# The clearing writes of the first stage, given out by ScalarE's queue one a step

## The edit

The clears are no longer issued by SyncE in three groups (16 behind the last weight load, 8 and 8 between the down-projection loads). ScalarE issues clear `i * 24 + f - 1` in step f of dense block i, behind the cast of the step before: clears 0 to 22 in steps 1 to 23 of block 0, clears 23 to 31 in steps 0 to 8 of block 1. The wait for the zeroed source moves with them to ScalarE.

```diff
 # SyncE
-            def clear(at):
-                if first:
-                    for n in at:
-                        sp.dma_start(xs[n * ZERO_ROWS * P:(n + 1) * ZERO_ROWS * P, :]
-                                     .rearrange("(p r) n -> p (r n)", r=ZERO_ROWS), nought)\
-                            .then_inc(zeroed, 16)
...
-            if first:
-                sp.wait_ge(nought_set, 1)
...
-            NZERO = SLOTS // (ZERO_ROWS * P)
-            clear(range(NZERO // 2))
             for c in range(NDOWN):
                 load_down(c)
-                if c % 2 == 1 and c < 4:
-                    clear(range(NZERO // 2 + (c // 2) * NZERO // 4, NZERO // 2 + (c // 2 + 1) * NZERO // 4))
...
 # ScalarE
+            def clear(n):
+                if first and 0 <= n < NZERO:
+                    if n == 0:
+                        act.wait_ge(nought_set, 1)
+                    act.dma_start(xs[n * ZERO_ROWS * P:(n + 1) * ZERO_ROWS * P, :]
+                                  .rearrange("(p r) n -> p (r n)", r=ZERO_ROWS), nought).then_inc(zeroed, 16)
+
             def dense(i):
                 b, nxt = blocks[i], i + 1 if i + 1 < NB else None
                 for f in range(FT):
                     silu(b, f)
                     if f >= 1:
                         high(b, f - 1)
+                    clear(i * FT + f - 1)
```

More of the change, by code:

```diff
@@ L390, in wait_low @@
                 eng.wait_ge(h_lo_done, dve_lows(i, f))
+        NZERO = SLOTS // (ZERO_ROWS * P)
         def down_of(i, f):
@@ L608, in _ @@
             pool.wait_ge(idx_ready, 1)
-            pool.wait_ge(zeroed, 16 * (SLOTS // (ZERO_ROWS * P)))
+            pool.wait_ge(zeroed, 16 * NZERO)
             for k in range(RT):
```

## The program it belongs to

```python
x = x + 0.5 * ffn(layernorm(x), gate_weight, gate_up_proj, down_proj)
x = x + attn(layernorm(x), ...)
x = x + 0.5 * ffn(layernorm(x), gate_weight, gate_up_proj, down_proj)

def ffn(x, ...):                      # 32 experts, inner size 96
    probs = softmax(x @ gate_weight.T)
    top_vals, top_idx = top_k(probs, 8)
    # keep the leading experts up to a share of 0.8, renormalise: combine[token, expert]
    for w_gu, w_d, ce in experts:
        g, u = split(x @ w_gu.T, 2)
        out += (silu(g) * u) @ w_d.T * ce[:, None]
```

## Baseline

| quantity | value |
|---|---|
| median of 3 runs | 2338.07 us (2336.48 to 2338.55) |
| the profiled execution: time, span | 2336.32 us, 2334.5 us |
| busy over the span: TensorE, VectorE, ScalarE, GpSimd | 87%, 70%, 51%, 34% |
| issue of the 32 clears, all on SyncE's queue | from 101.52 to 144.07 us |
| TensorE busy in 100 to 120, 120 to 140, 140 to 160 us | 19.85, 13.32, 12.39 us |
| TensorE granted clock in the same three stretches | 1.00, 0.74, 0.84 |
| DMA share in the same three stretches | 0.91, 1.03, 0.73 |
| DMA share in 80 to 100 us | 0.32 |

### Its profile

One profiled execution on the slowest core, in us unless ns is written; L12 is line 12 of the kernel. 1 busy time (PEld: TensorE's weight loads), 2 busy tenths in 40 slices (PEclk: granted clock), 3 DMA queues, 4 the chain that ended last, 5 costly groups with the idle time before them and its releaser, 6 DMA issues. The chain is left out here.

```text
span 2334.5 us, 45078 instructions
## 1 busy us (share of the span) xinstructions
PE 2022.9 (87%) x15568; PEld 1340.4 (57%) x15568; DVE 1633.0 (70%) x3673; ACT 1182.6 (51%) x2232; POOL 797.5 (34%) x645
## 2 busy tenths in 40 slices
PE   6979998889997884799989998845899999889998
PEld 3636665555554552577767777634465665555655
DVE  6756676667874773688888888733568666666885
ACT  3533334653322773788888888721342333554322
POOL 3434760006651442222233223211231763003661
PEclk9979999999998996899999999968899999999999
DMA  3470107992211446111111111033020113995120
GB/s 127 166 281 24 56 31 165 211 204 67 60 47 50 152 164 236 50 42 43 50 43 41 41 46 32 10 117 120 29 63 25 40 48 83 215 211 132 52 66 25
DMA packets 249555, 213.83 MB, mean 92 GB/s; under 512 B 154252, under 2 KB 213204, under 8 KB 249392
## 3 DMA queue, kind: packets, MB, share of 16 engines
q1 hardware_dynamic: 230960, 190.60, 28.6%
q0 software_dynamic: 18432, 21.07, 3.2%
HBM read 93.99 MB, written 113.34 MB: 89 GB/s over the span
## 5 line engine op out<-in xcount | busy, mean ns | idle before, releaser
L828 PE MATMUL ffn_gu<-ffn_x_hi,w_cut 128*128 128x512 bf16 x1920 | 617.7, 384 | 5.6 <-ACT ffn_sg L658 3.1
L658 ACT ACTIVATE ffn_sg<-ffn_gu 128x512 f32<-128x512 f32 x240 | 143.1, 597 | 540.9 <-PE ffn_gu L828 540.8
L1852 ACT ACTIVATE scan_arena<-scan_ps 128x512 bf16<-128x512 f32 (+4 forms) x640 | 329.4, 579 | 78.1 <-PE scan_ps L1923 50.5
L828 PE MATMUL ffn_gu<-ffn_x_lo,w_cut 128*128 128x512 bf16 x960 | 368.5, 384 | 0.0
L574 POOL DMA_INDIRECT ffn_arena<-ys,ffn_r_idx x192 | 206.1, 1073 | 458.0 <-DMA ys<-ffn_slot_temps 367.0
L866 PE MATMUL ffn_out<-w_cut,ffn_h_hi 128*128 128x256 bf16 x1920 | 330.8, 274 | 23.0 <-DVE ffn_h_lo L1167 22.4
L1152 DVE TENSOR_TENSOR ffn_su<-ffn_sg,ffn_gu 128x512 f32<-128x512 f32 x240 | 164.8, 687 | 223.8 <-PE ffn_gu L828 207.2
L828 PEld LDWEIGHTS ffn_gu<-ffn_x_hi,w_cut 128*128 128x128 bf16 x1920 | 191.2, 100 | 213.9 <-issue 14.6
L866 PE MATMUL ffn_out<-w_cut,ffn_h_lo 128*128 128x256 bf16 x960 | 263.3, 274 | 0.0
L1923 PE MATMUL scan_ps<-scan_arena 128*128 128x128 bf16 x2688 | 238.7, 220 | 13.5 <-ACT scan_arena L1852 9.5
L866 PEld LDWEIGHTS ffn_out<-w_cut,ffn_h_hi 128*128 128x128 bf16 x1920 | 187.0, 98 | 99.3 <-DVE ffn_h_lo L1167 19.1
(11 more groups left out here) (255 smaller groups left out, 3830.2 us busy)
## 6 DMA issues: line engine op xcount, KB each, us to landing
ys<-ffn_slot_temps SPq DMA_DIRECT2D x128, 256.0 KB, 3.2
xs<-ffn_arena SPq DMA_DIRECT2D x32, 512.0 KB, 8.8
cols<-qkv_cols SPq DMA_DIRECT2D x8, 1536.0 KB, 5.3
ffn_slot_temps<-ffn_w_dram SPq DMA_DIRECT2D x12, 768.0 KB, 4.8
rows<-qkv_rows SPq DMA_DIRECT2D x8, 1036.0 KB, 8.3
scan_rows<-rows SPq DMA_DIRECT2D x32, 259.0 KB, 2.9
scan_cols<-cols SPq DMA_DIRECT2D x32, 256.0 KB, 2.7
ffn_slot_temps<-down_s_dram SPq DMA_DIRECT2D x16, 384.0 KB, 5.1
```

Of the source, the lines that this page charges most:

```text
L658: nc.scalar.activation(sg[:, f % 2, :], g_ps[f % 2][:, :], ACT.Silu)\
L828: ins = nc.tensor.matmul(out[:, :], w(v, f, a, kk), xp[:, b.j, kk, :], start=(kk == 0 and n == 0), stop=(kk == KK - 1 and n == 2))
L1852: return nc.scalar.activation(out, in_, ACT.Copy, scale=scale)
```

## Timing with the edit

The edit saved 0.61% of the run time.

| | before | after |
|---|---|---|
| median (runs) | 2337.28 us (4: 2335.63 to 2338.55) | 2322.88 us (4: 2322.14 to 2324.56) |
| ratio, 95% interval | | 0.9939, 0.9927 to 0.9951 |
| the profiled execution: time, span | 2336.32, 2334.5 us | 2322.16, 2320.4 us |
| issue of the 32 clears | 101.5 to 144.1 us, SyncE | 34.6 to 183.9 us, ScalarE |
| median landing of a clear (512 KB) | 8.8 us | 2.8 us |

What follows compares the result with a forecast made beforehand. TensorE sets the pace, held up through ScalarE's waits for down-projection loads behind the clears. 18.6 us lost, less 4 to 5 for remaining waits and issues, gives a gain of about 14 us: 2324 us, between 2317 and 2332.

Steps and rivals of the forecast that it cites:

- Some 18.6 us are lost: Step 19 of block 0 to step 3 of block 1: 54.9 us against 36.3, so some 18.6 us lost to waits.
- 2 to 3 us stay, and about one more.: Down-projection loads from step 19: first piece still waits for the buffer GpSimd frees, 2 to 3 us; next pieces about one.
- the reference of 36.3 us for eight steps: Twice the 18.2 us that steps 23 to 3 take in the last stage, which has no clears.
- Perhaps 1 us of the issues shows.: ScalarE issues 32 transfers at about 0.4 us each, mostly while waiting for TensorE; perhaps 1 us shows.
- Nothing gives the gain back later.: After the stretch with the clears: the whole gain of about 14 us lasts to the kernel's end.
- The last clear may hold the scatter some 3 us, but the tiles are ready early: Block 1, scatter after step 8: held some 3 us, but gathered tiles ready about 10 us before TensorE asks.
- The rival, ScalarE blocked by its issues and weight loads late behind the clears.: Issues block ScalarE 1 us per clear, 32 us in all, weights land late: near 2345 us; slower by over 0.2% 0.04.

## Looking back

### Why the prediction was right

The forecast was 2324 us, between 2317 and 2332; the kernel took 2322.88 us. Its mechanism holds. Two terms of its sum were off, one too large and one missing, and they cancelled.

**The main cause.** The loads of the down-projection pieces stood behind a backlog of clearing writes in SyncE's queue; ScalarE, which cuts the pieces in order with its other work, waited for them, and with it the SiLU and TensorE. The change gives the clears out one a step on ScalarE's queue. ScalarE's waits for these loads fell from 23.1 us to 4.8 us, and the eight steps from step 19 of block 0 to step 3 of block 1 from 54.89 to 37.43 us. Of these 17.46 us 10.36 are TensorE's idle time and 7.10 its busy time for the same 189 matmuls, which it executed at a mean granted clock of 0.78 before and of 1.00 after. Three other arrangements bear on the cause. With the clears spread over block 0 but left on SyncE's queue the waits are 3.7 us and the stage from step 14 to step 8 takes 88.57 us (102.45 before, 88.11 after the change). With the clears in one burst on SyncE's queue, only moved behind the pieces, the waits are 4.0 us and the stage takes 87.23 us. With the clears in the stretch where they were, but on ScalarE's queue and three a step, the waits are 9.7 us and the stage takes 91.07 us, with the DMA engines still full. What counts is that the pieces don't stand behind the clears.

The page "DMA: Bandwidth & Descriptors" of the Trainium skill, section "Queues, rings and completion order", says that a DMA engine goes round the queues that have work for it, a packet at a time; the median landing of 5.4 us in place of 8.2, with the clears on the other queue, three a step, and the engines full, agrees with it. Its section "Issuing engines are not separate DMA queues" says that issuing from several engines saves only the time of the issue. No run here shows more throughput by a second queue. But with it, and the clears given out three a step, 11.4 us of the stage came back, so for a load that is waited for the measurement shows more than the time of the issue.

**"Some 18.6 us are lost"**, worked out as the eight steps against twice the four steps of the last stage. Right: 17.46 us came back up to step 3. The prediction told the loss as waiting alone; taken from whole steps, its 18.6 us also held the 7.10 us that TensorE's lower clock cost, which it did not name.

**"2 to 3 us stay, and about one more."** The two waits left are 3.23 and 1.60 us, a little more, for the reason given: the buffer is freed at 119.77 us and the load takes its time to land. But this term was subtracted in full, while the reference of 36.3 us for eight steps lies only 1.1 us under the measured 37.43. So most of it did not show in the steps. With all clears issued before these steps they took 36.29 us, and 36.55 with the clears behind the pieces.

**"Perhaps 1 us of the issues shows."** None does. An issue takes 0.34 us beside the SiLU that is running, and after 18 of them the SiLU of step 19 starts at 119.94 us against 120.06. The reason given, that ScalarE mostly waits 3 us or more in a step, was too strong: from 80 to 100 us before the change it was busy for 9.98 of 20 us, at some 4.8 us a step, which leaves about 2.4 us idle in a step.

**"Nothing gives the gain back later."** This step failed. Between steps 5 and 6 of block 1 3.12 us are given back. TensorE arrives 1.67 us too early for VectorE, which works through the routing and had been given slack by TensorE's own stalls before (wait 2.35 us against 0.68). The other 1.45 us went with a granted clock of 0.67 over the next 5 us. That the wait is VectorE's length was shown by moving two of its operations, needed only later, by one step: it fell to 1.55 us. With the clears spread over block 0 on SyncE's queue, all issued by 109 us, it stayed 2.35 us, so they have no part in it. Why the clock fell after the same wait of 2.35 us in the change (0.67) and with the burst behind the pieces, but not with the clears spread on SyncE's queue (1.00), stays open.

**"The last clear may hold the scatter some 3 us, but the tiles are ready early."** Right: it was held 2.3 us, and the way from step 8 to the first load of gathered tiles is 152.12 us in both kernels. But a later scatter is not free: with the clears behind the pieces the scatter started at 199.32 us, and 7.1 us were lost, not at the tiles but at the start of block 2: GpSimd's square root for it stands behind the first eight scatters, and TensorE waited 5.2 us for the rows that need the root.

**The rival, ScalarE blocked by its issues and weight loads late behind the clears.** It didn't happen with one clear a step: a weight piece landed in a median of 4.5 us, 4.7 before. With three a step into full DMA engines one issue took up to 2.22 us, and the waits that the profile puts down to issues came to 4.8 us; the time was still 2325.15 us.

So the sum came out right, 14 us, in part by luck: it was 18.6 less 4 to 5 for waits that stay and for issues; what was measured is 17.5 less 3.1 for a wait and a clock that it had not foreseen.

### What to carry to other kernels

A transfer that nobody waits for soon doesn't belong ahead of one that an in-order engine waits for: look, for each long wait on a DMA, at what was issued on the same queue in the microseconds before, and move the bulk ahead, behind or to another queue. Spread over steps in which the DMA engines were a third busy, the first 18 of the 32 clears (512 KB each) cost nothing that could be found; beside the later ones the eight steps that hold the loads of the pieces took about 1 us more (37.43 us) than with all clears issued before them (36.29). A stall can cost more than its own length: here 7.1 of 17.5 us were TensorE executing at a lower clock. After a stall is taken away, look at the next engine in the chain, here VectorE: it had used the stall to catch up, and takes a part of the gain back.

### What the runs showed of the hardware that was not expected

- An issue of a 512 KB write took ScalarE's queue 0.34 us beside the engine's own work when little was outstanding, and up to 2.22 us when the DMA engines were at a share of 0.88 to 1.00; the waits of ScalarE that the profile puts down to issues then came to 4.8 us over 32 issues.
- With the DMA engines as full as before, the same loads landed in a median of 5.4 us when the clears went out on another queue, three a step, and of 8.2 us behind bursts of clears on their own.
- Over the eight steps with the stalls TensorE took 37.96 us for 189 matmuls at a mean granted clock of 0.78, and 30.86 us for the same at 1.00 when most of the stalls were gone.
- After the same wait of 2.35 us TensorE's granted clock was 0.67 over 5 us in two executions (0.66 in the one with the burst behind the pieces) and 1.00 in another: 2.4 GHz in a part of the stretch and 1.2 in the rest, at a price of 1.45 us.
